# A four-layer graph network on one core: order of work inside a building turn, and where edge numbers and residual features are loaded

**Profile.** The page is one execution under the profiler, slowest core; times in us unless marked ns, Lnnn a source line. Parts: engine busy times, 40 slices in busy tenths (PEclk is TensorE's granted clock), DMA queues, the critical chain, the costliest instruction groups (busy, mean ns, idle before and its releaser), DMA issues.

```text
span 1508.4 us, 24480 instructions
## 1 busy us (share of the span) xinstructions
PE 1186.7 (79%) x9944; PEld 890.7 (59%) x9944; DVE 788.1 (52%) x951; ACT 595.4 (39%) x2308; POOL 161.5 (11%) x163
## 2 busy tenths in 40 slices
PE   0014878878787867777747999999999999999994
PEld 0012666666665656565636666777666666666772
DVE  5288998989988898999336000211100023322333
ACT  2345777777777777865501100000000000013223
POOL 1011312213131313132000000000000000000000
PEclk9956988798898998899968999999999999999997
DMA  5313365464646454543453466457788888753430
GB/s 123 71 43 86 129 196 190 152 233 133 241 143 212 160 184 160 197 188 130 181 160 87 149 192 193 150 170 253 257 288 279 289 296 277 263 175 117 129 112 17
DMA packets 138170, 264.24 MB, mean 175 GB/s; under 512 B 19792, under 2 KB 78330, under 8 KB 135028
## 3 DMA queue, kind: packets, MB, share of 16 engines
q1 hardware_dynamic: 133694, 252.87, 50.9%
q10 hardware_dynamic: 4334, 9.39, 2.2%
HBM read 180.63 MB, written 81.60 MB: 174 GB/s over the span
## 4 chain that ended last, share of the span: by engine, by line
PE 61%; ACT 14%; DMA 9%; DVE 5%; issue 1%; SPq 1%; POOL 1%; ACTq 0%; DVEq 0%
PE banks L784 38%; DMA sim_sum<-arena 8%; PE banks L683 6%; PE banks L663 4%; ACT arena L472 4%; ACT arena L509 4%; PE gx L641 4%; ACT arena L474 2%; ACT arena L567 1%; PE banks L798 1%; DMA arena<-in_x 1%; PE banks L666 1%; PE banks L665 1%; ACT countsT L498 1%; PE banks L839 1%
## 5 line engine op out<-in xcount | busy, mean ns | idle before, releaser
L784 PE MATMUL banks<-arena 125*128 125x375 bf16 (+3 forms) x2750 | 443.2, 320 | 14.4 <-ACT arena L567 14.2
L784 PEld LDWEIGHTS banks<-arena 125*128 125x128 bf16 (+1 forms) x2750 | 309.5, 113 | 143.7 <-ACT arena L567 20.4
L663 PE MATMUL banks<-arena 128*128 128x375 bf16 x650 | 229.6, 367 | 87.2 <-ACT arena L474 78.8
L472 ACT CAST arena<-banks 128x750 bf16<-128x750 f32 x250 | 172.4, 689 | 91.6 <-PE banks L666 68.0
L567 ACT COPY arena<-banks 128x375 f32<-128x375 f32 (+1 forms) x50 | 18.5, 423 | 385.6 <-PE banks L784 385.6
L665 PE MATMUL banks<-arena 128*128 128x125 bf16 x650 | 158.5, 244 | 0.0
L666 PE MATMUL banks<-arena 128*128 128x125 bf16 x650 | 158.4, 244 | 0.0
L641 PE MATMUL gx<-arena 125*128 125x364 bf16 x425 | 75.5, 331 | 94.0 <-DVE arena L1003 94.0
L457 ACT ACTIVATE countsT<-arena 125x128 bf16<-125x128 f32 x425 | 124.6, 305 | 43.3 <-DMA arena<-in_edge_attr 43.3
L1035 DVE TENSOR_TENSOR arena<-iota,countsT 128x4992 bf16<-128x4992 bf16 (+2 forms) x50 | 138.0, 2761 | 6.2 <-PE cnt L670 6.2
L1037 DVE TENSOR_TENSOR arena<-arena,countsT 128x4992 bf16<-128x4992 bf16 (+2 forms) x50 | 137.9, 2758 | 1.7
(11 more groups left out here) (209 smaller groups left out, 1541.1 us busy)
## 6 DMA issues: line engine op xcount, KB each, us to landing
arena<-sim_sum SPq DMA_DIRECT2D x50, 1562.5 KB, 6.6
sim_sum<-arena SPq DMA_DIRECT2D x125, 312.5 KB, 7.9
arena<-count_all SPq DMA_DIRECT2D x50, 781.2 KB, 4.5
arena<-in_edge_attr SPq DMA_DIRECT2D x24, 952.0 KB
count_all<-arena SPq DMA_DIRECT2D x25, 781.2 KB, 10.0
count_ctrl<-arena SPq DMA_DIRECT2D x25, 781.2 KB, 11.5
arena<-count_ctrl SPq DMA_DIRECT2D x25, 781.2 KB, 4.4
countsT<-in_L_gnn_wt_w ACTq DMA_DIRECT2D x16, 512.0 KB, 4.4
```

The lines of the kernel that those rows point to most:

```text
L472: nc.scalar.copy(st_c[b % 2][:, :, lo:hi, :], ps[:, 0:hi - lo, B:3 * B].rearrange("p c (m n) -> p m c n", n=B)).then_inc(S["set_out"], 1)
L663: nc.tensor.matmul(to[:, 0:3 * B].rearrange("p (k n) -> p k n", n=B), hot[:, SRC, i, :], hot[:, HI:CTL + 1, i, 0:B], start=first, stop=Fal ...
L784: last = nc.tensor.matmul(acc[h][:, 0:HALF[h]].rearrange("p (b n) -> p b n", n=B), lhs, piece[:, lo:hi, r, :], start=(s == 0 and p3 == 0), ...
```

**Starting point.**

| | before |
| --- | --- |
| median of 3 runs | 1513.33 us (1512.21 to 1515.44) |
| the profiled execution, time and span | 1510.26 us, span 1508.4 us |
| busy, whole span | PE 1186.7, DVE 788.1, ACT 595.4, POOL 161.5 us |
| busy from 300 to 450 us | PE 120.80, DVE 134.48, ACT 115.17, POOL 36.70 us of 150 |
| granted PE clock, 300 to 450 us | 0.88 |
| busy from 800 to 1500 us | PE 663.01, DVE 142.57, ACT 79.26 us of 700 |
| granted PE clock, 800 to 1500 us | 0.99 |

**Task.**

```python
x = LN(x + relu((x + segsum(x[src], dst)) @ new_w.T + lin_b))          # layer 0
x = LN(x + relu(segsum(where(ty2 == 0, x[src] @ Wd.T + bd, x[src] @ Wc.T + bc), dst) + x @ Ws.T + bs))
q = l2norm(question); sim = l2norm(edge_attr) @ q                       # one number per edge
y = x                                                                   # layer 2, two rounds
y = 0.5 * y + 0.5 * segsum(y[src] * sim[:, None], dst) / deg            # twice
x = LN(x + y)
x = LN(x + GRU(segsum(x[src] @ Wm.T + bm + embed[ty9], dst), x))        # layer 3
```

**Patch.** SP: in a turn the stores of the evicted row come ahead of the load of edge attributes; waits before the last row's stores go. The residual x and the second batch of edge numbers, loaded behind attribute chunk 1 before, are spread over chunks 2 to 5. Layer 0's residual is loaded a second time into its own tile `x0`, which lies where the attribute buffers were, as soon as the last attributes are used; before it was loaded into `xb` after building. Three ring pieces, not two, are loaded ahead, the first two waits earlier; the ring's order in memory is reversed. ACT: the square root of a chunk's norms goes ahead of the eviction of the second half row; the copy of layer 0's sums (`hT`) goes from the middle of a turn to its end, behind the features; the second part of the split of x moves one turn later. PE: the read of the overflow number goes from behind the building to ahead of its last `first_layer`, and the wait for all evictions becomes a wait for all `hT` copies. DVE: `edge_part(1)` moves from turn 0 to turn 2, and the third part of the split of x from turn 1 to turn 2. Scratch of the overflow path moves in memory.

```diff
@@ -58,7 +58,7 @@
 SLOTS_S = 7
 RING = 4
 
-EARLY = 2
+EARLY = 3
 ELEMS = NPIECE * 128 * ROW
 F = 12
 FN = F + 1
@@ -129,13 +129,14 @@
 
         P_RING, P_XS0, P_XS1, P_XB, P_XT, P_CT, P_WORK, P_OBUF = 0, 12800, 17600, 22400, 25600, 28725, 31850, 35664
 
-        ring = at(P_RING, [RING, 3200])
+        ring = at(P_RING, [RING, 3200])[:, ::-1, :]
         xa = sb("xa", [128, NB, D])
         xb = at(P_XB, [NB, D])
         xT = at(P_XT, [N])
         cT = at(P_CT, [N])
         xs3 = [at(p, [3, NB, D], BF16) for p in (P_XS0, P_XS1)]
         obuf = at(P_OBUF, [GW])
+        x0 = at(P_RING, [NB, D], F32, B)
 
         attr_buf = [at(A_ATTR + n * JM * D, [JM, D], lanes=B) for n in range(2)]
         st_s = [at(A_STS + n * GB * B, [GB, B]) for n in range(SLOTS_S)]
...
@@ -306,25 +307,13 @@
                 sp.dma_start(to.rearrange("p (b n) -> p b n", n=GW), dense_g[m][:, g * GB:(g + 1) * GB, k * GW:(k + 1) * GW])\
                     .then_inc(piece_in[turn % RING], 16)
 
+            def edges(k):
+                a = (dst, src, ty2, ty9)[k]
+                for c, w in PARTS[1]:
+                    sp.dma_start(ei[:, k, AT[c]:AT[c + w]].rearrange("p (c j) -> p c j", j=JS[c]), edge_dram(a, c, w)).then_inc(S["ld_edges2"], 16)
+
             for i in range(FIRST, LAST):
-                n = i + 4
-                if n < NC:
-                    if n >= 2:
-                        sp.wait_ge(S["dots_done"], 2 * (n - 1))
-                    for lo, hi in ((0, 112), (112, B)):
-                        sp.dma_start(attr_buf[n % 2][lo:hi, 0:JS[n], :], attr_dram(n)[lo:hi]).then_inc(attr_in[n % 2], 16)
-                if n == 1:
-                    sp.dma_start(xa[0:B, :, :], x.rearrange("(b p) d -> p b d", p=B)).then_inc(S["ld_x"], 16)
-                    for k, a in enumerate((dst, src, ty2, ty9)):
-                        for c, w in PARTS[1]:
-                            sp.dma_start(ei[:, k, AT[c]:AT[c + w]].rearrange("p (c j) -> p c j", j=JS[c]), edge_dram(a, c, w)).then_inc(S["ld_edges2"], 16)
                 b = i - 3
-                if b == NB - 1:
-                    sp.wait_ge(S["dots_done"], 2 * NC)
-                    for k in range(2):
-                        sp.wait_ge(row_out[k], 32 * 3)
-                    for k in range(SLOTS_S):
-                        sp.wait_ge(sim_out[k], 16 * (FIVES * NB // SLOTS_S - 1))
                 if 0 <= b < NB:
                     for k in range(FIVES):
                         sp.wait_ge(S["set_out"], 2 * (SETS * b + 2 * k + 2))
@@ -333,15 +322,34 @@
                             .then_inc(sim_out[u % SLOTS_S], 16)
                     for m in range(2):
                         sp.dma_start(dense_b[m][b], st_c[b % 2][:, m, :, :].rearrange("p s n -> p (s n)")).then_inc(row_out[b % 2], 16)
+                n = i + 4
+                if n < NC:
+                    if n >= 2:
+                        sp.wait_ge(S["dots_done"], 2 * (n - 1))
+                    for lo, hi in ((0, 112), (112, B)):
+                        sp.dma_start(attr_buf[n % 2][lo:hi, 0:JS[n], :], attr_dram(n)[lo:hi]).then_inc(attr_in[n % 2], 16)
+                if n == 2:
+                    edges(0)
+                if n == 3:
+                    sp.dma_start(xa[0:B, :, :], x.rearrange("(b p) d -> p b d", p=B)).then_inc(S["ld_x"], 16)
+                if n == 4:
+                    edges(1)
+                    edges(2)
+                if n == 5:
+                    edges(3)
+                if n == NC:
+                    sp.wait_ge(S["dots_done"], 2 * NC)
+                    sp.dma_start(x0[:, :, :], x.rearrange("(b p) d -> p b d", p=B)).then_inc(S["ld_x0"], 16)
+                if n == NC + 3:
+                    sp.wait_ge(S["routed"], NC)
+                    load(0, 0, 0)
             for k in range(SLOTS_S):
                 sp.wait_ge(sim_out[k], 16 * len(range(k, NB * FIVES, SLOTS_S)))
+            load(0, 0, 1)
+            load(0, 0, 2)
             for k in range(2):
                 sp.wait_ge(row_out[k], 32 * len(range(k, NB, 2)))
             sp.sem_inc(S["built"], 1)
-            sp.wait_ge(S["l0_done"], NB)
-            sp.dma_start(xb[0:B, :, :], x.rearrange("(b p) d -> p b d", p=B)).then_inc(S["ld_x0"], 16)
-            for k in range(EARLY):
-                load(0, 0, k)
             sp.wait_ge(S["dots_done"], 2 * NC)
             sp.wait_ge(S["nov_ready"], 1)
             over_n = sp.value_load(nov_i[0:1, 0:1], min_val=0, max_val=E)
@@ -375,6 +383,8 @@
                         turn = (n * G + g) * G + k
                         if turn >= RING:
                             sp.wait_ge(S["piece_used"], turn - RING + 1)
+                        if turn == RING - 1:
+                            sp.wait_ge(S["lin_free"], G)
                         if turn >= EARLY:
                             load(n, g, k)
             out_v = out.rearrange("(b p) d -> p b d", p=B)
@@ -461,7 +471,6 @@
             def evict(b, sets):
                 if sets[0] == 0 and b >= 2:
                     act.wait_ge(row_out[b % 2], 32 * (b // 2))
-                    act.wait_ge(S["l0_done"], b - 1)
                 for k in sets:
                     u, part = b * FIVES + k // 2, slice(3 * (k % 2), 3 + 2 * (k % 2))
                     lo, hi = GB * (k // 2) + part.start, GB * (k // 2) + part.stop
@@ -474,26 +483,26 @@
                     nc.scalar.copy(st_s[u % SLOTS_S][:, part, :], ps[:, 0:hi - lo, 0:B]).then_inc(S["set_out"], 1)
 
             for i in range(FIRST, LAST):
-                if 0 <= i - 3 < NB:
-                    evict(i - 3, range(5, SETS))
                 n = i + 1
                 if 0 <= n < NC:
                     act.wait_ge(S["norm_in"], n + 1)
                     if n >= 2:
                         act.wait_ge(S["recip_done"], n - 1)
                     nc.scalar.activation(normr[:, n % 2, 0:JS[n]], norm2[:, n % 2, 0:JS[n]], ACT.Sqrt).then_inc(S["norm_out"], 1)
+                if 0 <= i - 3 < NB:
+                    evict(i - 3, range(5, SETS))
                 n = i + 3
                 if 0 <= n < NC:
                     squares(n, range(0, min(12, JS[n])))
+                if i == 2:
+                    act.wait_ge(S["xs_rest"], 1)
+                    nc.scalar.copy(xs_a[:, 1, :, :], x_t).then_inc(S["xs_mid"], 1)
                 b = i - 1
                 if 0 <= b < NB:
                     act.wait_ge(S["routed"], i + 1)
                     if b >= 2:
                         act.wait_ge(S["hot_full"], 2 * (b - 1))
                         act.wait_ge(S["feat_done"], b - 1)
-                    if b >= 2:
-                        act.wait_ge(S["l0_done"], b - 1)
-                        nc.scalar.copy(hT[:, (b - 2) * B:(b - 1) * B], acc0).then_inc(S["h_out"], 1)
                     for h, batch in enumerate(batches(b)):
                         nc.scalar.copy(fields(b, h), slots[:, 0:6, b % 2, batch.start:batch.stop].unsqueeze(3).to_broadcast([128, 6, len(batch), 4]))
                     nc.scalar.copy(ftab[:, b % 2, :, 0], slots[:, CTL, b % 2, :])
@@ -525,9 +534,6 @@
                 if i == 0:
                     act.wait_ge(S["ld_x"], 16)
                     nc.scalar.copy(xs_a[:, 0, :, :], xa[0:B, :, :]).then_inc(S["xs_hi"], 1)
-                if i == 1:
-                    act.wait_ge(S["xs_rest"], 1)
-                    nc.scalar.copy(xs_a[:, 1, :, :], x_t).then_inc(S["xs_mid"], 1)
                 n = i + 1
                 if 0 <= n < NC:
                     w = JS[n]
@@ -540,6 +546,10 @@
                     act.wait_ge(S["sims_done"], n + 1)
                     nc.scalar.copy(fq[:, n % 2, 0:ALL, 0:w, :], sim3[:, n % 2, :, 0:w].unsqueeze(3).to_broadcast([B, 3, w, 4]))\
                         .then_inc(S["fq_done"], 1)
+                b = i - 3
+                if 0 <= b < NB:
+                    act.wait_ge(S["l0_done"], b + 1)
+                    nc.scalar.copy(hT[:, b * B:(b + 1) * B], acc0).then_inc(S["h_out"], 1)
                 if 0 <= i - 2 < NB:
                     evict(i - 2, range(0, 5))
 
@@ -549,10 +559,6 @@
                     lo, hi = c * 4, min(NB, c * 4 + 4)
                     to = countsT[0:FN, :] if turn == 0 else xT
                     nc.scalar.copy(to[:, lo * B:hi * B], tp[(turn * 7 + c) % 2][0:to.shape[0], 0:(hi - lo) * B]).then_inc(S["t_free"], 1)
-
-            for b in (NB - 2, NB - 1):
-                act.wait_ge(S["l0_done"], b + 1)
-                nc.scalar.copy(hT[:, b * B:(b + 1) * B], acc0).then_inc(S["h_out"], 1)
 
             USED = {L1B: 0, L2A: G, L2B: 2 * G, L3: 3 * G}
 
@@ -688,6 +694,9 @@
             for i in range(FIRST, LAST):
                 if 0 <= i < NC:
                     route(i)
+                if i - 3 == NB - 1:
+                    pe.wait_ge(S["nov_ready"], 1)
+                    over_n = pe.value_load(nov_i[0:1, 0:1], min_val=0, max_val=E)
                 if 0 <= i - 3 < NB:
                     first_layer(i - 3)
                 if 0 <= i + 1 < NC:
```

(17 more changed lines are left out.)

**Predicted.** The prediction took DVE's work to bound a building turn, at not below some 23 us. Gains of 40 us in full turns, about 16 at the end and 17 at the start sum to 73 us: 1440 us, between 1415 and 1470.

**Outcome.** Faster: a run takes 5.0% less time than it did.

The changed kernel takes 1436.86 us (median of 4 runs, 1435.71 to 1437.59) beside 1512.77 us before in the same runs: ratio 0.9498, 95% interval 0.9479 to 0.9517, some 76 us less.

The account below looks back on a forecast made before the run.

Parts of the forecast that it names:

- the sum: Whole kernel: gains of 40, about 16 and 17 us add to 73 us, giving 1440 us.
- The full turns: Middle of building: a turn falls from 25.5 to about 23.5 us, 40 us over about 20 turns.
- DVE is the engine that sets the turn: Building, 300 to 450 us: DVE busy 134.48 of 150 us, its only listed wait for ACT's square root, 2.1 us a turn.
- knots: Building turns: square root behind the half-row eviction, and stores issued after the attribute load; both removed, no separate size given.
- The start: Start of kernel: x and edge-number loads queued behind attributes ACT awaits; spreading them gives back 17 us.
- about half: Start of kernel: share of DVE's 34.2 us wait for ACT's features that spreading the loads should return, 17 us.
- The end: End of building: the 18.19 us wait for residual x goes, some 8 us of layer-0 work replaces it; about 16 us.
- The other side: Building: attributes land late behind stores, ACT waits 3 us in some 24 turns; about 1545 us; chance of slower 0.04.

**Why the sum was right and the ring was not seen.**

The prediction was 1440 us, within 1415 to 1470 us; the kernel takes 1436.86 us. That the sum is so close is partly luck: of its three terms, 40, 16 and 17 us, the traces show 38.5, 11.8 (8.2 for what was meant) and 23.6 us, and the errors of the last two cancel for the most part. The main cause of the gain: ACT no longer waits in the middle of a turn for PE's layer-0 products before copying them out. That move alone, made in the kernel before, took 1511.98 to 1472.46 us, 39.5 us less; put back alone in the changed kernel, it cost 33.6 us. The gain of the whole change is 76 us. The two smaller causes are the places of the loads at the start (21.8 us when put back) and the early load of the residual at the end (some 8 us by the traces).

**The full turns, sized right, for a wrong reason.** The prediction said that some 20 full turns fall from 25.5 to about 23.5 us, 40 us in all. In the traces 22 turns, from DVE's ranking of chunk 3 to that of chunk 25, fell from 25.33 to 23.58 us on average, 38.5 us. The step that failed is "DVE is the engine that sets the turn", with the 2.1 us wait for the square root as what it loses. DVE was the busiest engine there (134.48 of 150 us), and its waits added up to the gain, but before the change the chain of work of a turn did not go through DVE: it ran from ACT's dot products over the late store, ACT's eviction, PE's route and first_layer and the copy back to ACT's dot products, a ring that takes 25.50 us. The square root moved ahead alone changed nothing (0.9990, 0.9975 to 1.0004), and DVE went on waiting 2.1 us each time. DVE's own work, 23.68 us in a full turn, is what a turn falls to once the ring is shorter than that: it is the floor, so the size came out, but it was not the cause. The Trainium skill, in "Perfetto Trace Analysis", section Identifying the Most-Contended Engine, takes the engine of highest occupancy as the one to work on first. In this stretch that is DVE, and moving ahead the one thing that DVE waited for gained nothing; moving one copy in the program of ACT, an engine busy 115.17 of the 150 us, gained 39.5 us. The measurement decides.

**Stores ahead of the load, and the copy's place.** The prediction named both as knots and gave no share to either. They are links of one ring, so their gains do not add. Alone, the stores gave 22.1 us and the copy's move 39.5 us. With the whole change the 22 turns took 518.8 us, only 5.3 us less than the 524.1 us with the copy's move alone. In the changed kernel, putting the stores back behind the load cost only some 6 us. With the copy's move made alone, the chain of work shows why it gave so much: it lets PE's first_layer, 4.4 us, run beside ACT's work and not within it. It did not bring every turn down to DVE's work, though: with the store still late, the ring went on in the first half of building, now over ACT's squares, at 24.40 us a turn (nine turns of the chain). Only in the whole change, with the stores ahead as well, is the chain of a turn DVE's alone, 23.68 us.

**The start, 17 us predicted, 23.6 us in the traces and 21.8 us by experiment.** That spreading these loads shortens the wait was right, and the term too small: not "about half" of DVE's 34.2 us wait came back but about two thirds. What the prediction did not see is where the time is lost. It had x and the edge numbers queued behind the attributes that ACT waits for. SP's own rows of the timeline show the other order: x and the edge numbers stand ahead, and until 49.40 us the load of the third chunk had not been issued at all. Before (start us, duration us, what):

```profile
8.52 0.37 SPq L317 DMA_DIRECT2D xa<-in_x  x1
8.94 26.17 SPq L320 DMA_DIRECT2D arena<-in_dst  x2
35.15 4.74 SPq L320 DMA_DIRECT2D arena<-in_src  x2
39.93 9.42 SPq L320 DMA_DIRECT2D arena<-in_edge_type  x4
49.40 27.66 SPq L315 DMA_DIRECT2D arena<-in_edge_attr  x6
```

After:

```profile
6.48 17.16 SPq L330 DMA_DIRECT2D arena<-in_edge_attr  x6
23.68 8.16 SPq L313 DMA_DIRECT2D arena<-in_dst  x2
```

Issuing the edge numbers, in runs of 17 four-byte words, held SP from 8.94 to 49.40 us, and the attributes of the third chunk went out behind that; after the change the loads of the first three chunks have all been issued by 23.64 us (6.48 + 17.16). The Trainium skill, in "Perfetto Trace Analysis", section DMA Instruction — HWDGE (DVE, Sync), says that the sequencer is free only once all descriptors of a transfer are generated, and that with more of them than the buffer holds the DMA engines start before that. The trace agrees as far as it goes: issues that hold SP for 26.17 us, where the load of x, with nine times the bytes of one edge array, holds it for 0.37 us. x and the edge numbers were put back together, so the runs do not divide the 21.8 us between them.

**The end, 16 us predicted, 8.2 us in the traces for what was meant.** The wait for x did go, but what takes its place, the last layer-0 products, a copy and a linear step, was sized at 8 us and is 16.7 us. The timeline of the kernel after, from the last layer-0 products to DVE's first step (idle time before in brackets):

```profile
686.51 4.37 PE L689 MATMUL banks<-arena 125*128 125x125 bf16 x75 [1.17 <-ACT arena L483]
...
690.72 0.33 PE L691 MATMUL banks<-ident_bf,arena 125*128 125x125 bf16 x3
691.08 0.27 ACT L552 COPY xa<-banks 128x125 f32<-128x125 f32 x1 [4.63 <-PE banks L691]
...
697.64 0.43 PE L746 MATMUL cnt<-zrow 125*128 125x300 bf16 x1 [6.59 <-issue]
...
703.25 0.69 DVE L1211 SCALAR_TENSOR_TENSOR arena<-banks,arena 125x512 f32<-125x512 f32 x1 [3.58 <-PE banks L806]
```

From 686.51 to 703.25 us is 16.7 us: 4.5 us of products, a stand of 6.59 us in which PE waits for nothing that the profile shows, at the place where its program steps over the overflow code, and 5.6 us up to DVE's step. The same stand was there before (5.53 us) under the load of x, where it cost nothing. Before, the same stretch ran from 751.83 to 776.79 us, 25.0 us, so it gave 8.2 us. From the last chunk's ranking to the end the kernel gained 11.8 us; the other 3.6 us came in what lies around that stretch, most of it in the last turns of building. The early loads of x and of ring pieces were not tried alone: these are readings of the traces.

**The other side** that the prediction named, attributes that land late behind the stores and hold ACT 3 us in each of some 24 turns, about 1545 us, did not come: the list of waits from 150 to 600 us has no wait of ACT for attributes, before or after. That 1545 us is also not what its own terms give: 24 waits of 3 us on top of 1513 us are 1585 us, and the whole gain of 16 us at the end leaves 1569 us.

**What to carry to other kernels.**

The busiest engine and its waits give the floor of a repeated turn, not what sets it: follow the chain of work through one whole turn, and if it comes back to its own start without passing the busiest engine, shorten the ring by taking out of an engine's program order a wait for work that nothing near needs. Links of one ring are worth their gain once, so price them together, and expect that breaking one leaves little for the other (here 5.3 us). Before a transfer in many short pieces is put ahead of a large one on the same queue, look at how long its issue holds the queue.

**What the runs showed of the hardware.**

Issuing transfers of short runs can hold the issuing engine for many microseconds: the pair of issues for one edge array (178 KB in runs of 68 and 32 bytes) took 4.74 us on SP, and the first such pair, right behind the load of 1562.5 KB of x, 26.17 us. In the kernel after, two such pairs, each behind a load of attributes, took 8.16 and 12.95 us. The profile does not show why a pair behind a large load is the longer; that it had to wait for that load to drain is an argument, not a measurement.

After PE's stand of 6.59 us at the end of building its granted clock was low, though it was full before. The windows of the kernel after around it (stretch in us, its length, busy us and instructions of PE, its weight loads, DVE, ACT and POOL, then the granted PE clock, the DMA share and GB/s):

```profile
650.00:691.00 41.00, 32.79 (x468) 27.05 (x466) 18.52 (x9) 22.89 (x51) 2.70 (x1) 1.00 0.59 222
691.10:697.60 6.50, 0.00 (x0) 0.00 (x0) 0.00 (x0) 0.24 (x1) 0.00 (x0) 0.86 0.97 306
697.60:702.30 4.70, 3.81 (x17) 3.52 (x18) 1.45 (x7) 0.00 (x0) 0.00 (x0) 0.50 0.06 17
702.30:708.00 5.70, 3.26 (x26) 2.87 (x25) 3.52 (x6) 1.03 (x2) 0.00 (x0) 0.98 0.00 0
```

Full clock (2.4 GHz) while it built, then idle, then 0.50 (1.2 GHz) for the 4.70 us of the first linear step, then 0.98. A pair of the matmuls of this step took 0.63 us at the lower level and 0.38 us at the higher.
